# Local-attention tower on one core: three orders of the same work changed, on VectorE, TensorE and ScalarE

## What was changed

Only the order of calls in three lists changes. On TensorE the key transposes `turn_T` 2 and 3 move from ahead of `norm_T` to behind the four `expand` products. On ScalarE both `gelu` calls come ahead of the two key copies. On VectorE the second, third and fourth division (`keep_o`) come earlier in the list, and `add_residual` and `norm` move from behind the rotation of the keys to ahead of its last two steps.

```diff
--- before.py
+++ after.py
@@ -1261,11 +1261,11 @@
                 A(project, 5, range(0, 1))
                 shift_x1(u, b)
                 A(project, 5, range(1, KC))
-                A(turn_T, 2)
-                A(turn_T, 3)
                 norm_T(u, b)
                 for g in range(4):
                     expand(u, b, g)
+                A(turn_T, 2)
+                A(turn_T, 3)
                 A(scores, 0)
                 ff_T(u, b)
                 contract(u, b)
@@ -1395,10 +1395,10 @@
                 A(keep_turned, 1)
                 A(keep_v, 5)
                 keep_yT(u, b)
+                gelu(u, b, 0)
+                gelu(u, b, 1)
                 A(keep_turned, 2)
-                gelu(u, b, 0)
                 A(keep_turned, 3)
-                gelu(u, b, 1)
                 keep_fT(u, b)
                 A(exp, 0)
 
@@ -1543,19 +1543,19 @@
                         f(*nxt, *a)
                 bounded_scores(u, b, 1)
                 keep_o(u, b, 0)
+                keep_o(u, b, 1)
                 A(sum_squares, 0)
+                keep_o(u, b, 2)
+                A(sum_squares, 1)
                 A(turn_cosine, 0)
-                keep_o(u, b, 1)
-                A(sum_squares, 1)
-                keep_o(u, b, 2)
+                keep_o(u, b, 3)
                 A(turn_cosine, 1)
                 A(add_sine, 0)
-                keep_o(u, b, 3)
                 A(normalize, 0)
+                add_residual(u, b)
+                norm(u, b)
                 A(add_sine, 1)
                 A(normalize, 1)
-                add_residual(u, b)
-                norm(u, b)
                 keep_gate(u, b, 0)
                 keep_gate(u, b, 1)
                 keep_up(u, b, 0)
```

## The program it belongs to

```python
for i in range(DEPTH):                                   # 6 layers
    x = attn_layer(shift_tokens(x), Wqkv[i], q_scale[i], k_scale[i], Wo[i]) + x
    x = ffn_layer(shift_tokens(x), ln_g[i], ln_b[i], W1[i], b1[i], W2[i], b2[i]) + x

def attn_layer(x, Wqkv, qs, ksc, Wo):                    # 16 heads of 64
    q, k, v = (sh(t) for t in jnp.split(x @ Wqkv, 3, -1))
    q = l2norm(q) * qs
    k = l2norm(k) * ksc
    q = q * cos * scale + rotate_half(q) * sin * scale
    k = k * cos * inv + rotate_half(k) * sin * inv
    out = local_attention(q, k, v)                       # windows of 64, softmax over the own and the last window
    return out.transpose(0, 2, 1, 3).reshape(b, n, INNER) @ Wo

def ffn_layer(x, g, bln, W1, b1, W2, b2):
    xn = (x - mu) / jnp.sqrt(var + 1e-05) * g + bln
    a, gate = jnp.split(xn @ W1 + b1, 2, -1)             # 2 x 682
    return a * jax.nn.gelu(gate, approximate=False) @ W2 + b2
```

## Where the time went without the edit

| what | value |
|---|---|
| median of three runs | 6134.64 us (6132.31 to 6142.02) |
| the profiled execution | 6131.62 us, span in the profile 6129.8 us |
| granted TensorE clock, mean of the span | 0.956 of full speed |
| TensorE busy | 5070.2 us, 83% |
| VectorE busy | 3237.0 us, 53% |
| ScalarE busy | 2642.5 us, 43% |
| GpSimd busy | 1730.3 us, 28% |
| copy of a full PSUM bank by ScalarE (`lt_pT`, 128x512) | 600 ns each |
| VectorE idle before the rotated halves are added (L1463) | 477.5 us in 192 times, for GpSimd's `lt_turn_s` |

### Profiler output for the unedited kernel

The page is one execution under the profiler, slowest core; times in us unless marked ns, Lnnn a source line. Parts: engine busy times, 40 slices in busy tenths (PEclk is TensorE's granted clock), DMA queues, the critical chain, the costliest instruction groups (busy, mean ns, idle before and its releaser), DMA issues. The chain is left out here.

```text
span 6129.8 us, 101713 instructions
## 1 busy us (share of the span) xinstructions
PE 5070.2 (83%) x32560; PEld 3382.3 (55%) x32560; DVE 3237.0 (53%) x6482; ACT 2642.5 (43%) x5783; POOL 1730.3 (28%) x1348
## 2 busy tenths in 40 slices
PE   4799995888888888888888888888888886888699
PEld 2477774555555555555555555555555554666466
DVE  4466664555555555555555555555555555666322
ACT  1233332454544544545445445454454553433222
POOL 1000001334334333343333333433433332332100
PEclk8899997999999999999999999999999998989799
DMA  0000002101020012000020002100011002000000
GB/s 14 5 14 12 12 14 92 39 25 26 23 71 22 25 26 70 25 24 24 25 69 25 24 24 71 26 23 23 23 51 26 23 25 86 15 10 9 17 6 6
DMA packets 133381, 179.21 MB, mean 29 GB/s; under 512 B 20263, under 2 KB 111002, under 8 KB 131420
## 3 DMA queue, kind: packets, MB, share of 16 engines
q1 hardware_dynamic: 132572, 178.19, 10.1%
q0 software_dynamic: 768, 0.53, 0.0%
HBM read 99.73 MB, written 20.99 MB: 20 GB/s over the span
## 5 line engine op out<-in xcount | busy, mean ns | idle before, releaser
L1075 PE MATMUL lt_a<-lt_wqkv,lt_xsT 128*128 (+1 forms) x2304 | 1141.2, 611 | 91.1 <-ACT lt_xsT L1303 53.3
L1615 POOL TENSOR_TENSOR lt_rn<-lt_ss,lt_minus_half 128x16 f32<-128x16 f32 x192 | 656.5, 3419 | 1980.3 <-DVE lt_ss L1448 1980.3
L1075 PEld LDWEIGHTS lt_a<-lt_wqkv,lt_xsT 128*128 128x128 f32 x2304 | 394.1, 191 | 389.5 <-issue 369.1
L1618 POOL TENSOR_TENSOR lt_turn_s<-lt_raw,lt_rot_s 128x512 f32<-128x512 f32 x384 | 574.9, 1517 | 0.0
L1075 PE MATMUL lt_o<-lt_w,lt_yT 128*128 128x341 f32 x1536 | 466.4, 456 | 61.6 <-ACT lt_yT L1361 61.6
L1463 DVE TENSOR_TENSOR lt_turn_c<-lt_turn_c,lt_turn_s 128x1024 f32<-128x1024 f32 x192 | 235.5, 1227 | 477.5 <-POOL lt_turn_s L1618 477.5
L1340 ACT ACTIVATE lt_sm<-lt_sm,lt_minus_max 128x128 f32<-128x128 f32 x1536 | 468.4, 388 | 5.6 <-DVE lt_minus_max L1437 4.4
L1075 PE MATMUL lt_o<-lt_wo,lt_oT 128*128 128x256 f32 x1536 | 416.3, 419 | 0.7 <-ACT lt_oT L1353 0.7
L1075 PEld LDWEIGHTS lt_o<-lt_w,lt_yT 128*128 128x128 f32 x1536 | 284.1, 190 | 214.6 <-issue 45.8
L1322 ACT ACTIVATE lt_v<-lt_a 128x512 f32<-128x512 f32 x192 | 114.7, 598 | 659.7 <-PE lt_a L1075 659.7
L1446 DVE TENSOR_REDUCE lt_ss<-lt_turn_s 128x16 f32<-128x1024 f32 x192 | 233.1, 1214 | 288.1 <-ACT lt_turn_s L1313 271.8
(11 more groups left out here) (256 smaller groups left out, 9914.6 us busy)
## 6 DMA issues: line engine op xcount, KB each, us to landing
lt_v_back<-lt_v SPq DMA_DIRECT2D x192, 260.0 KB, 2.9
lt_wqkv<-in_ffn_wqkv SPq DMA_DIRECT2D x6, 3072.0 KB, 15.7
lt_xs<-tower_rows SPq DMA_DIRECT2D x196, 64.0 KB, 1.8
lt_x<-tower_rows SPq DMA_DIRECT2D x98, 128.0 KB, 2.6
tower_rows<-lt_out_tile SPq DMA_DIRECT2D x96, 128.0 KB, 1.7
ma_qz<-qT_all SPq DMA_DIRECT2D x64, 128.0 KB, 2.2
lt_w<-in_ffn_w SPq DMA_DIRECT2D x6, 1364.0 KB
lt_trig<-in_trig SPq DMA_DIRECT2D x49, 128.0 KB, 2.7
```

Of the source, the lines that this page charges most:

```text
L1075: return nc.tensor.matmul(out, lhsT, rhs, start=start, stop=stop)
L1615: nc.gpsimd.tensor_tensor(rn[:, half, :], ss[:, half, :], minus_half[:, :], ALU.pow).then_inc(rn_ready, 1)
L1618: last = nc.gpsimd.tensor_tensor(turn_s[:, half, :, first:first + H2], raw[b][:, half, :, other:other + H2], rot_s[:, half, first:first + ...
```

## On the chip

Slower: a run takes 3.1% more time than it did.

The changed kernel took 6326.74 us (median of 4 runs, 6321.95 to 6329.86) against 6133.48 us (median of 4, 6129.96 to 6142.02) for the kernel before: a ratio of 1.0312, 95% interval 1.0294 to 1.0330, slower by some 193 us. The forecast of 6220 us had the right sign; the measured time lies above its range of 6090 to 6290 us.

What follows compares the result with a forecast made beforehand. TensorE was taken to bound the tower: 0.4 us a unit gained by the order, 1.5 us lost to its low clock, a loss of 85 to 100 us, so 6220 us was predicted, range 6090 to 6290 us.

Steps and rivals of the forecast that it cites:

- The gain of the order: TensorE's path per unit, clock aside: 0.4 + 1.8 - 1.1 - 0.7, a gain of 0.4 us, 40 us in 96 units.
- 0.4 us for earlier query transposes: Query transposes on TensorE start some 0.4 us earlier, as the last division (0.42 us) no longer stands ahead of the normalisation.
- 1.8 us for the wait for the residual: TensorE's 1.79 us wait for the residual goes, as VectorE now computes it beside GpSimd.
- 1.1 us for the key transposes: Key transposes ran where TensorE waited for the norm anyway; moved, they add about 1.1 us to its path.
- 0.7 us for the wait for their copies: After the moved key transposes, the scores wait about 0.7 us for the key copies.
- the low clock would be exposed: Transposes and output product after idle 1.7 and 0.46 us run 1.5 us longer at 1.2 GHz; the residual wait hid it.
- The size of the low clock: Low stretches in 6-7 of ten units at the first place, 3-4 at the second: one a unit at 1.5 us.
- The idle time itself: TensorE's idle time joins to one stretch of about 2.7 us, with a second of about 2.4 us around the norm transposes.
- 100 at most: Net loss over the kernel: 1.5 - 0.4 = 1.1 us a unit, given as 100 us in all at most.

## Looking back

### Why the forecast had the right sign and was too small

**The main cause is TensorE's clock.** The change gathers TensorE's idle time into one stretch of 3.3 us ahead of the query transposes and one of 1.5 us and 0.7 us around the transposes of the norm, just ahead of the expanding products. At these the granted clock fell to 0.50 (1.2 GHz) in every one of 79 units (a unit is the work on 128 rows, some 44 us of the timeline), 6.0 us a unit instead of 1.4. Such a time at 0.50 is a low stretch, and a unit with one is said to fall. With both idle stretches filled by 36 transposes a unit whose result nothing uses, and the order of the changed kernel otherwise kept, no unit fell, and the kernel took 6083.82 us instead of 6326.74. So the low clock costs about 243 us, or 2.57 us a unit (44.37 against 41.80), and the new order by itself gains 0.50 us a unit (42.30 to 41.80), 48 us.

**The gain of the order: right.** The forecast added 0.4 us for earlier query transposes, 1.8 us for the wait for the residual, less 1.1 us for the key transposes and 0.7 us for the wait for their copies, 0.4 us in all. Measured at full clock: 0.41, 1.85 and, ahead of the norm, 0.06 us gained, and 1.81 us lost behind it (transposes 1.04, wait 0.91, less a short wait that went away), 0.50 us in all.

**Why the 0.4 us came: right in size, by luck in one premise.** The forecast held that the rotation through GpSimd takes as long as before and still sets when the queries are added, so that only the last division's 0.42 us are gained. The division's time was gained: the addition of the rotated queries starts 19.78 us into a unit in both kernels, the normalisation behind it at 21.05 us instead of 21.47. But the addition no longer waits for GpSimd: over the program these waits were 477.5 us in 192 times before and 10.6 us after. GpSimd's first root took 3.92 us before, when VectorE's cosine product of 1.22 us started 0.09 us ahead of it, and takes 2.93 us now that VectorE is idle for its first 1.9 us. The first two rows are of the kernel before, the others of the changed one:

```profile
3029.26 1.22 DVE L1455 TENSOR_TENSOR lt_turn_c<-lt_raw,lt_rot_c 128x1024 f32<-128x1024 f32 x1
3029.35 3.92 POOL L1615 TENSOR_TENSOR lt_rn<-lt_ss,lt_minus_half 128x16 f32<-128x16 f32 x1 [22.40 <-DVE lt_ss L1448]
...
3034.49 2.93 POOL L1615 TENSOR_TENSOR lt_rn<-lt_ss,lt_minus_half 128x16 f32<-128x16 f32 x1 [23.35 <-DVE lt_ss L1448]
3037.39 3.56 POOL L1618 TENSOR_TENSOR lt_turn_s<-lt_raw,lt_rot_s 128x512 f32<-128x512 f32 x2
3040.28 1.74 DVE L1455 TENSOR_TENSOR lt_turn_c<-lt_raw,lt_rot_c 128x1024 f32<-128x1024 f32 x1
3040.90 3.88 POOL L1615 TENSOR_TENSOR lt_rn<-lt_ss,lt_minus_half 128x16 f32<-128x16 f32 x1
3041.95 1.24 DVE L1463 TENSOR_TENSOR lt_turn_c<-lt_turn_c,lt_turn_s 128x1024 f32<-128x1024 f32 x1
```

VectorE's own second cosine product, put later and slowed from 1.21 to 1.74 us beside GpSimd's sine product, now ends last, and that it does so just when GpSimd ended before is luck. GpSimd's second root in turn takes 3.88 us instead of 2.90, and its 192 roots together 654.9 us against 656.5. The Trainium skill, "SBUF — State Buffer", section "SBUF: two separate sides", describes the port pair that VectorE and GpSimd share as "an **exclusive lock**, not a bandwidth split". The stretched instructions on both sides fit that, but not every overlap does: the addition of 1.24 us in the last row ran inside GpSimd's second root and was as short as elsewhere. No run here separates the two engines, so the reason for these lengths stays argued, not shown.

**That the low clock would be exposed: right.** The forecast held that the wait for the residual had hidden the low clock and that the change takes this wait away. In the kernel before, 34 of 82 units fell at the query transposes, and a unit was no longer for it (42.30 us with and without), because the wait for the residual absorbed it. The Trainium skill describes such a pattern for a bf16 kernel in "TensorE: Matmul & The Clock Gate", section "A second HAM failure mode: psum-queue depth-cycling": short idle pieces between groups of products, frequent enough, make the clock swing between two levels. The trace agrees: before the change it fell around idle times of 1.69 and 0.46 us, parted by four transposes.

**The size of the low clock: the step that failed.** The forecast took one low stretch a unit at 1.5 us, by which the work of a fallen unit was longer in the kernel before. Measured, the low clock cost 2.57 us a unit (41.80 us is a unit with both idle stretches filled and no low stretch):

| low stretches after the change | units of 79 | unit, us | above 41.80 us |
|---|---|---|---|
| one of about 6.8 us behind the first idle stretch | 40 | 44.67 | 2.87 |
| one of about 3.4 us behind each of the two | 19 | 44.59 | 2.79 |
| one of about 3.4 us at the expanding products | 20 | 43.56 | 1.76 |

The count was underrated (59 of 79 units at the first place and 39 at the second, where the forecast took 0.65 and 0.35 of the units), and above all the length: half of the units stay low for twice the length of any low stretch of the kernel before, and there the transposes and the output product took 1.97 and 3.62 us instead of 1.09 and 1.89, 2.9 us with the projection behind them. Gathering the idle time is what lengthens them: with the divisions back in their old places and all else as changed every low stretch lasted about 3.4 us, with the divisions alone moved half of them lasted 6.8. Why 3.3 us of idle time gives the long ones in some units and not in others, the runs do not show.

The idle time itself was also underrated, 2.7 us for a measured 3.3 us. The forecast joined the 1.69 and 0.46 us and left out the wait of 1.16 us for a division ahead of the first transposes of attended values; the earlier divisions take that one away too (with them alone moved it was gone, and the one wait of 3.3 us was there), and its time also collects ahead of the query transposes. A small slip stands beside it: 1.1 us in 96 units are 106 us, not 100 at most. With both terms as measured, the forecast's sum is 2.57 - 0.50 = 2.07 us in 96 units, 199 us, or 6332 us.

**How the parts share it.** With the divisions alone moved the kernel took 6167.45 us: every unit fell, and the wait for the residual hid all but 0.36 us. With everything moved but the divisions it took 6222.06 us. In the changed kernel with only the idle stretch ahead of the query transposes filled it took 6162.05 us, so that place costs 165 us and the one at the norm the other 78 us.

### What to carry to other kernels

Idle time of the engine that sets the pace is not worth its length alone: where it stands counts, as waits gathered into one piece can cost the clock of the work behind them, and a wait that follows can hide that cost until a reordering removes it. Ahead of such a change, look in the trace for stretches of low granted clock that cost nothing now, price them as exposed, and allow for longer ones than seen so far; and list every wait that the change takes away, as its time may come back elsewhere. Where a gathered wait can't be avoided, products that only fill it and don't delay what follows can return more than the reordering itself: here 243 us, of which 48 us remain against the kernel before.

### What the runs showed of the hardware that was not expected

- Low stretches had two lengths. All 34 in the units of the kernel before lasted about 3.4 us; behind 3.3 us of unbroken idle time half of the units had one of about 6.8 us, although TensorE was busy without a pause for more than the last five us of it. Which unit got which length followed a fixed order over the whole stretch looked at. In the changed kernel it was, again and again: two units with a long one, one with a low stretch at the expanding products alone, one with a short one at each place (40, 20 and 19 units). With the divisions alone moved, long and short took turns, 41 against 41.
- With 0.69 us of idle time left ahead of the query transposes and 0.2 us ahead of those of the norm (0.7 us behind them stayed), no unit of 83 fell; with 1.5 us and 0.7 us left at the norm, 40 of 82 did. The filling was done by transposes of the identity, and the granted clock stayed at 1.00 through it.
- Where the idle time came in pieces of 1.69 and 0.46 us, the share of units that fell there was not settled by these pieces alone: 34 of 82 in the kernel before, and 8 of 80 with the same pieces in the changed kernel with its divisions put back, where 46 units fell at the expanding products instead. The runs do not show why.
- VectorE's additions and cosine products went from 1.23 and 1.22 us to 1.46 and 1.48 us on average, at unchanged size, where they fell beside GpSimd: the second cosine product and the second addition of a unit took 1.74 and 1.69 us, the first ones 1.21 and 1.23. VectorE was busy for 3375.7 us instead of 3237.0. That is not what made the change slow: with both idle stretches filled VectorE was busy for 3374.3 us, and the kernel took 6083.82 us.
